# Edge placement of a graph kernel: from 125 to 128 partitions, with 176 filling edges

## What was changed

The edges are laid out as 128 partitions by 392 columns (49 chunks). 128 x 392 is 50,176, the number of padded nodes, so 176 filling edges lie behind the real ones in the last partition; filling edge k joins padded node 50,000 + k with itself. Each of the five edge loads is now one of 127 whole partitions and one of the 216 real edges of the last partition. The type and the weights of the filling edges are copied from the first 176 edges, and their ends from a small tile that GpSimd writes (`pads`). VectorE waits for all 15 transfers. All tiles of the stage with EP partitions have 128 instead of 125, the 0/1 matrices `before`, `after` and `ones` too.

```diff
@@ -27,7 +27,8 @@
 ROUNDS = 1 + -(-(EDGES - 2 * P) // P)
 R_EXTRA = NG * CAP
 SLOTS = R_EXTRA + (ROUNDS - 1) * NG * P
-EP, ET = 125, 400
+EP, ET = P, NPAD // P
+LAST_E, PADS = EDGES - (P - 1) * ET, NPAD - EDGES
 MW = 8
 W_NODE, W_TYPED, W_COL, W_EW, W_PLAIN = range(5)
 EPS = 1e-5
@@ -35,7 +36,7 @@
 CH = ET // UN
 NS = 2
 OVER = float(1 << 23)
-assert NG % 2 == 1 and EP * ET == EDGES and ET % UN == 0 and R_EXTRA % P == 0 and SLOTS < 1 << 23 and LAST_P * J + (NG - 1) * GN == NODES
+assert NG % 2 == 1 and NODES == EDGES and LAST_E + PADS == ET and ET % UN == 0 and R_EXTRA % P == 0 and SLOTS < 1 << 23 and LAST_P * J + (NG - 1) * GN == NODES
 
 
 class Scope:
@@ -192,6 +193,7 @@
         et = sb("type_sb", [EP, ET], I32)
         ws = {"fwd": sb("w_in_sb", [EP, ET], F32), "rev": sb("w_out_sb", [EP, ET], F32)}
         ew = sb("ew_sb", [EP, ET], F32)
+        pads = sb("pads", [1, PADS], I32)
         ti, tj, tk = (sb(f"tmp_{n}", [EP, ET], I32) for n in "ijk")
         tf, tb = sb("tmp_f", [EP, ET], F32), sb("tmp_b", [EP, ET], BF16)
         key = sb("key", [EP, ET, 2 * NS], F32)
@@ -227,13 +229,14 @@
         ph, pt = ps("p_hist", [P, 512], F32), ps("p_t", [P, 512], F32)
 
         s_load, s_weights, s_c, s_zero, s_empty, s_filled = (sem(f"e_{n}") for n in ("load", "weights", "const", "zero", "empty", "filled"))
+        s_pads = sem("e_pads")
         s_dve, s_hot, s_hotw, s_rest = (sem(f"e_{n}") for n in ("dve", "hot", "hotw", "rest"))
         s_rank, s_ranked = [sem(f"e_rank{i}") for i in range(NS)], [sem(f"e_ranked{i}") for i in range(NS)]
         s_begin, s_hotg, s_over, s_pick, s_post = (sem(f"e_{n}") for n in ("begin", "hotg", "over", "pick", "post"))
         s_end, s_idx, s_pay, s_ready, s_order, s_near = (sem(f"e_{n}") for n in ("end", "idx", "pay", "ready", "order", "near"))
         s_sent = [[sem(f"e_sent{i}_{u}") for u in range(UN)] for i in range(NS)]
         s_mt, s_mr, s_mb, s_deg, s_inv, s_root = (sem(f"e_{n}") for n in ("mt", "mr", "mb", "deg", "inv", "root"))
-        BEGIN, END = 6, 10
+        BEGIN, END, LOADS = 6, 10, 15
 
         def many(ap):
             return ap[:, :].rearrange("p (c u) -> p c u", u=UN)
@@ -245,18 +248,25 @@
             @block.sync
             def _(sp):
                 for t, a in ((ends["fwd"], dst), (ends["rev"], src), (et, etype), (ws["fwd"], w_in), (ws["rev"], w_out)):
-                    sp.dma_start(t[:, :], a.rearrange("(p t) -> p t", t=ET)).then_inc(s_load, 16)
+                    sp.dma_start(t[0:P - 1, :], a[0:(P - 1) * ET].rearrange("(p t) -> p t", t=ET)).then_inc(s_load, 16)
+                    sp.dma_start(t[P - 1:P, 0:LAST_E], a[(P - 1) * ET:EDGES].rearrange("(p t) -> p t", p=1)).then_inc(s_load, 16)
+                for t, a in ((et, etype), (ws["fwd"], w_in), (ws["rev"], w_out)):
+                    sp.dma_start(t[P - 1:P, LAST_E:], a[0:PADS].rearrange("(p t) -> p t", p=1)).then_inc(s_load, 16)
+                sp.wait_ge(s_pads, 1)
+                for s in names:
+                    sp.dma_start(ends[s][P - 1:P, LAST_E:], pads[:, :]).then_inc(s_load, 16)
                 for t, a in w.loads:
                     sp.dma_start(t if isinstance(t, bass.AP) else t[:, :], a).then_inc(s_weights, 16)
                 sp.wait_ge(s_empty, 4)
                 for s in names:
                     sp.dma_start(m.meta[s][0:R_EXTRA, :].rearrange("(p a) w -> p (a w)", p=P),
                                  empty[:, :, :].rearrange("p a w -> p (a w)")).then_inc(s_filled, 16)
-                sp.wait_ge(s_load, 16 * 5)
+                sp.wait_ge(s_load, 16 * LOADS)
                 sp.wait_ge(s_weights, 16 * len(w.loads))
 
             @block.gpsimd
             def _(pool):
+                pool.iota(pads[:, :], [[1, PADS]], base=EDGES, channel_multiplier=0).then_inc(s_pads, 1)
                 pool.memset(before[:, :], 1.0).then_inc(s_zero, 1)
                 pool.memset(after[:, :], 1.0).then_inc(s_zero, 1)
                 pool.wait_ge(s_zero, 2)
@@ -299,7 +309,7 @@
                 link(dve.scalar_tensor_tensor(out=raw[:, 0:NB], in0=m.iota[0:EP, 0:NB], scalar=256.0, in1=fold[:, 0:NB],
                                               op0=ALU.is_ge, op1=ALU.mult)).wait()
                 link(dve.tensor_tensor(code[:, :], m.iota[0:EP, 0:NB], raw[:, 0:NB], ALU.add))
-                dve.wait_ge(s_load, 16 * 5)
+                dve.wait_ge(s_load, 16 * LOADS)
                 link.wait()
 
                 link(dve.reduce_max(wm[:, 0:1], ws["fwd"][:, :], AXX))
```

## What the kernel has to compute

```python
h = jnp.maximum(_layernorm(x, axis=-1), 0.0)
x = x + gcn(h, edge_index, W, b)                 # msg = (h @ W)[src] * norm, summed by dst
...
x = x + rgcn_twice(h, src, dst, edge_type, ew)   # ew = (w - w.min()) / (w.max() - w.min() + 1e-8)
...
a_in  = segment_sum(feat_in[src] * iw[:, None], dst, num_segments=n)
a_out = segment_sum(feat_out[dst] * ow[:, None], src, num_segments=n)   # then gates
...
x = x + gcn_three_times(h, edge_index, W0, b0, W1, b1, W2, b2)
```

## Baseline

| | before |
|---|---|
| time, median of 3 runs | 7322.32 us (7303.75 to 7333.66) |
| profiled execution, its own time | 7358.53 us |
| its span | 7356.8 us |
| placement, up to the first work of the next stage | about 1305 us |
| GpSimd busy in 0 to 1305 us | 981.18 us |
| VectorE busy in 0 to 1305 us | 1094.42 us |
| TensorE matmuls busy in 0 to 1305 us | 1022.67 us |
| granted TensorE clock in 0 to 1305 us | 0.96 |

### Its profile

The page is one execution under the profiler, slowest core; times in us unless marked ns, Lnnn a source line. Parts: engine busy times, 40 slices in busy tenths (PEclk is TensorE's granted clock), DMA queues, the critical chain, the costliest instruction groups (busy, mean ns, idle before and its releaser), DMA issues. The chain is left out here.

```text
span 7356.8 us, 107275 instructions
## 1 busy us (share of the span) xinstructions
PE 5455.4 (74%) x25435; PEld 3752.8 (51%) x25435; DVE 4197.0 (57%) x15185; ACT 2907.8 (40%) x6519; POOL 4520.0 (61%) x4402
## 2 busy tenths in 40 slices
PE   6888887557888799966658787788866666666776
PEld 4555554454545444434436666455545545554555
DVE  8888887664444344456657777577733333333444
ACT  5666665664555322234432122366722222221000
POOL 5777777336555466566655554566566656665665
PEclk9999999778999899978879999899977777777777
DMA  1000000666777677757754444577734334334554
GB/s 37 3 3 3 3 3 3 223 224 230 272 260 282 231 285 285 279 199 242 244 190 170 163 166 169 203 273 271 269 118 124 124 111 125 123 124 132 166 165 152
DMA packets 355634, 1222.99 MB, mean 166 GB/s; under 512 B 102862, under 2 KB 110432, under 8 KB 329908
## 3 DMA queue, kind: packets, MB, share of 16 engines
q1 hardware_dynamic: 216724, 982.46, 36.9%
q0 software_dynamic: 138784, 239.18, 12.8%
HBM read 597.10 MB, written 623.29 MB: 166 GB/s over the span
## 5 line engine op out<-in xcount | busy, mean ns | idle before, releaser
L732 POOL DMA_INDIRECT gath<-table_a,slots_fwd x1323 | 1282.9, 970 | 837.5 <-issue 351.4
L732 POOL DMA_INDIRECT gath<-table_b,slots_fwd x882 | 866.4, 982 | 516.0 <-issue 236.1
L732 POOL DMA_INDIRECT gath<-typed,slots_fwd x882 | 852.9, 967 | 530.0 <-issue 236.1
L732 POOL DMA_INDIRECT gath<-table_b,slots_rev x441 | 419.7, 952 | 391.4 <-PE gate_out_agg L827 236.3
L966 PE MATMUL gcn_pn<-w_l,gcn_aggS 128*128 128x128 f32 x1568 | 331.4, 342 | 396.8 <-issue 382.6
L283 POOL DMA_INDIRECT meta_fwd<-pay_fwd,idx x400 | 489.0, 1223 | 192.8 <-issue 180.2
L283 POOL DMA_INDIRECT meta_rev<-pay_rev,idx x400 | 483.7, 1209 | 121.9 <-issue 121.9
L457 ACT ACTIVATE hotw<-hotc,part_fwd 125x128 bf16<-125x128 bf16 x1200 | 393.9, 391 | 396.4 <-DVE hotc L368 336.3
L966 PEld LDWEIGHTS gcn_pn<-w_l,gcn_aggS 128*128 128x128 f32 x1568 | 272.0, 242 | 441.9 <-issue 440.7
L478 PE MATMUL p_weights<-hot,hotw 125*128 125x392 bf16 x2400 | 471.4, 333 | 15.8 <-ACT hotw L457 3.0
L419 DVE CUSTOM_DVE_ANT_0 junk<-p_rank,hot 125x392 f32<-125x392 f32 x800 | 419.5, 559 | 92.6 <-PE p_rank L478 73.6
(11 more groups left out here) (317 smaller groups left out, 13249.3 us busy)
## 6 DMA issues: line engine op xcount, KB each, us to landing
typed<-gcn_first_tab SPq DMA_DIRECT2D x49, 2048.0 KB
typed<-rgcn_first_tab SPq DMA_DIRECT2D x49, 2048.0 KB
gate_sums<-gate_out_u SPq DMA_DIRECT2D x49, 1024.0 KB
gated_u<-gate_sums SPq DMA_DIRECT2D x49, 1024.0 KB
table_a<-dense_a SPq DMA_DIRECT2D x49, 512.0 KB
x_state<-dense_x SPq DMA_DIRECT2D x49, 512.0 KB
gcn_first_xt<-x_state SPq DMA_DIRECT2D x49, 512.0 KB
x_state<-gcn_first_xo SPq DMA_DIRECT2D x49, 512.0 KB
```

The source lines that it names most:

```text
L732: pool.indirect_dma_start(self.m.gath[par][k][:, :], None, self.table, bass.IndirectOffsetOnAxis(ap=at, axis=0)).then_inc(self.s_gath[par] ...
```

## Timing with the edit

The edit cost 8.6% of the run time.

The kernel after takes 7948.26 us (median of 8 runs, 7916.65 to 7967.39), the kernel before 7319.53 us (median of 8 runs, 7300.59 to 7352.66). The ratio is 1.0856, 95% interval 1.0831 to 1.088: the change makes the kernel 629 us slower, and 7275 us was forecast. The profiled execution has a span of 7947.5 us, beside 7356.8 us before.

What follows compares the result with a forecast made beforehand. Slots were to bound the edge placement: 104 + 48 x 23 = 1208 us, last scatter near 1228 instead of 1299 us, 71 us less. Part was kept back, leaving 47 us: 7275 us, range 7225 to 7330.

Steps and rivals of the forecast that it cites:

- The late loads: Start of edge placement: 127-partition loads put 0.99 MB on one DMA engine at 25 GB/s, 40 us; everything starts 32 us later.
- The faster scatter: GpSimd in edge placement: 128-row scatters might take a gather's 0.94 us, not 1.19; a chunk falls from 24.5 to about 20 us.
- The faster weight loads: TensorE in edge placement: weight loads fall from 137 to 98 ns, 64 a chunk, partly hidden; a chunk taken as 23 us.
- the slots come at their own pace beside faster scatters: Edge placement: slots set the pace at 23 us a chunk, last at 1208 us; the last scatter ends 20 us later.
- the three gains: Edge placement: one chunk fewer (24 us), scatters at about 20 us a chunk, and slots at 23 us through faster weight loads.
- The strongest contrary case: Edge placement: scatter slow for its direction, not its 125 rows, and loads over 32 us late; no gain, about 7330 us.

## Looking back

### Why the prediction was wrong

The prediction was 7275 us, 45 us faster; the change made the kernel 629 us slower. In the edge placement, the part ahead of the layers, VectorE and TensorE compute slot numbers for the edges, eight columns of edges (a chunk) at a time, and GpSimd scatters each chunk's edges by them, in a burst of sixteen scatters.

**The late loads: right.** It was forecast that a load of 127 partitions runs over one DMA engine at 25 GB/s, 40 us for 0.99 MB, and that all starts 32 us later. The trace has 0.07 of the sixteen DMA engines busy, about one, at 24 GB/s, VectorE's preparation at 48.8 instead of 15.2 us, and the first slots at 105.5 us where 104 was forecast. With the loads split into 112 and 15 partitions VectorE started at 13.4 us. The Trainium skill states the rule in "DMA: Bandwidth & Descriptors", section "Why a DMA increments its semaphore by 16 and not by 1": the largest number up to sixteen that divides the slowest dimension, 127 partitions to one engine. By that rule, the trace agrees.

**The faster scatter: right.** A scatter of 128 rows takes 0.96 us, of 125 rows 1.19 us, with all else of the kernel kept. The packets change with the row count too: one scatter of 125 rows shows as five packets of 800 bytes and eleven of 100 bytes that take about 0.1 us each, one of 128 rows as sixteen packets of 256 bytes that take about 0.03 us, with sixteen of 4 bytes in both. How that costs GpSimd the 0.23 us is not shown.

**The faster weight loads: right.** It was forecast that TensorE's weight loads of 125 columns get faster as loads of 128. They fell from 137 to 99 ns. The Trainium skill, "TensorE: Matmul & The Clock Gate", section "Weight-path perf modes — Fast Weight Load (FWL) and DoubleRow", ties the fast load to the full 128 columns and types other than fp32; this trace agrees for bf16. A chunk was forecast at 23 us, and where nothing disturbs it the kernel after needs 22.1 to 22.7 us.

**The step that failed: that the slots come at their own pace beside faster scatters.** The prediction took the three gains as independent and put the last slots at 1208 us. They came at 1887.4 us. The placement adds up so: the first slots 33 us later; 48 intervals of 37.1 us instead of 49 of 24.3 us, 593 us more; from the last slots to the end of the last scatter 17 us less. That is 609 us by the end of the last scatter. The fewer columns gave their 24 us, and 12.9 us more in each of 48 chunks took back 617 us.

**The main cause, shown both ways.** The scatters of 128 rows follow each other every 1.27 us, sixteen in a burst, and at this rate the signals of TensorE's finished matmuls reach VectorE only when the burst ends or nearly so. VectorE reads the ranks (`p_rank`) 9 to 14 us late in nearly every chunk. With scatters of 125 rows and all else of the change kept (the last three partitions' edges left out), the kernel took 7325.0 us beside 7343.7 us of before, and its last scatter ended at 1296 us. With scatters of 128 rows and nothing else of the change, it took 7898.9 us, and its last scatter ended at 1897 us. It is the rate: with a memset of GpSimd and a wait for it behind each scatter, the same 128-row scatters 1.46 us apart leave a median wait of 2.2 us instead of 11.3, and 1.57 us apart none, with the last slots at 1196.8 us where 1208 was forecast. With the memsets GpSimd then ends last, at 1355 us and so 56 us later than in the kernel before. It is not ScalarE's table load, which begins within 0.2 us of most of these waits: with 2 table loads instead of 50 the waits had a median of 14.2 us, and in a kernel with its 50 table loads that ran in the same group 14.2 us too. It is not GpSimd's restart after a pause: in 222 us of scatters without a pause VectorE did 83 instructions, after 591 in the 157 us before.

**The placement before had hardly any such wait, because its scatters were slow.** At 1.49 us a scatter, GpSimd was the bound by a little, and VectorE lost 8 us to such waits between 200 and 1200 us. Making the slow link 20% faster broke the link that feeds it.

**The layers of the kernel before had such waits, and the prediction did not look at them.** There GpSimd gathers rows of the same 128 a time, 1.25 us apart. ScalarE's waits for TensorE in one of the layers (3860 to 4625 us), and one of them in the timeline:

```profile
ACT gate_out_nx L1612 <- remote: 378.6, 51, 10.4
```

```profile
3921.26 0.60 PE L987 MATMUL gate_out_px<-ident,gate_out_nT 128*128 128x128 f32 x4
3921.27 0.94 POOL L732 DMA_INDIRECT gath<-table_b,slots_rev  x1 [0.30 <-issue]
...
3926.26 0.94 POOL L732 DMA_INDIRECT gath<-table_b,slots_rev  x1 [0.30 <-issue]
...
3929.07 0.58 ACT L1612 COPY gate_out_nx<-gate_out_px 128x512 f32<-128x512 f32 x1 [8.84 <-remote]
```

TensorE's four matmuls are done at 3921.86 us by their modelled end, and ScalarE, which waits for them, starts at 3929.07 us, 7.2 us later, with gathers in between. That the gathers cause it was not tested. But the forecast rested on a scatter that would be as fast as these gathers, and beside them the trace already had TensorE's signals late.

**The clock is a consequence.** TensorE's granted clock over the placement is 0.80 after and 0.96 before. In the kernel after, TensorE falls to the lower level (0.5, 1.2 GHz) in each chunk from the third to the last but one, 3 to 7 us after one of these waits begins, and in the kernel with scatters 1.57 us apart it is 1.00 from 112 to 1190 us.

**The strongest contrary case was the wrong one.** It named scatters that stay slow and loads later than 32 us, at about 7330 us. The case that came true was a faster engine that disturbs a chain which does not use it.

**What stays open.** Where the signal is held is not shown. The Trainium skill, "Perfetto Trace Analysis", section "Per-instruction lifecycle: what the profiler-reported window actually captures", says that a matmul's end in the profile is estimated, and that the acknowledgement of PSUM and the spread of the signal come behind it. This trace agrees as far as it goes, with the signal 10.7 us behind the modelled end. So it may be the matmul's own last writes or the signal alone. The hold-up is TensorE's: in one of the waits of the kernel with 2 table loads ScalarE's signal stands in the records at 726.40 us, right behind its instruction, while TensorE's for a matmul that ended at 724.01 us by the model comes at 737.90 us. In the long run of scatters VectorE went on one column every 30.80 us, which is eleven matmuls of 2.8 us each (an estimate), though only three of them give a signal; that speaks for matmuls that are themselves late to be done, each in its turn, and not for lost signals. There the wait also ended 20 us after the last scatter, which points to a backlog; where it stands is not shown. Nor is it shown why the first 6 us of each burst, with columns 4 to 6 in them, go free. Every execution here was recorded by the profiler, and no run shows the hold-up without the recording.

### What to carry to other kernels

An engine that runs beside the critical chain can slow it through its rate alone: before a helper queue is made faster, ask what else is in flight while it bursts, and after it look for waits that end with no instruction near ("remote") and with the end of the burst. Look for them ahead of the change too, where the same engine already runs at the rate that it will get. If a chain loses time beside a stream of small indirect scatters, spacing them is a small edit and tells at once: 0.3 us more between scatters here took the waits from 11 us to none. It is a test and not yet a gain: the spaced scatters ended 56 us later than those of the kernel before. And 128 partitions are not 127 and one: the transfers must be split in numbers that many DMA engines divide, such as 112 and 15.

### What the runs showed of the hardware

- Indirect scatters of 128 rows of 32 bytes, 1.27 us apart, hold up TensorE's completion signals: 9 to 14 us in bursts of sixteen, up to 65 us in an unbroken run of 176, where the last wait ended 20 us after the last scatter. At 1.46 us apart the hold-up was about 2 us, at 1.57 us none.
- Signals of ScalarE passed on time in the same stretch, 0.01 us behind the end of its instruction.
- Beside gathers of 128 rows 1.25 us apart TensorE's signals to ScalarE came up to 7.4 us behind the modelled ends; that the gathers cause it was not tested.
- An indirect scatter of 125 rows costs GpSimd 1.19 us, one of 128 rows 0.96 us.
- A load of 127 partitions of 1568 bytes moved 24 GB/s; loads of 125 partitions had moved 127 GB/s, and the split into 112 and 15 partitions 146 GB/s.
